# A two-layer graph network: the first layer's gathered rows staged through an edge-ordered table in HBM, and its bin places made tile by tile

### What does this kernel compute?

```
h = maximum(layernorm(x), 0)                       # x: 6250 nodes x 64
z = concatenate([h[src], edge_attr_32])            # 206250 edges, sorted by dst
m = relu(z @ W1 + b1) @ W2 + b2
msum = segment_sum(m, dst);  deg = segment_sum(1, dst)
x = x + gamma * normalize(msum / maximum(deg, 1) + h) + beta      # layer 0
h = maximum(layernorm(x), 0)
q, k, v = h[src] @ wq, h[dst] @ wk, h[dst] @ wv    # 4 heads of 16
e = exp(clip(sum(q * k), -10, 10))
x = x + segment_sum(e / (segment_sum(e, src)[src] + 1e-8) * v, src)   # layer 1
```

### What does the change do?

The rows are no longer gathered window by window but block by block in edge order: 44 blocks of 35 tiles and 4 of 18, 1612 tiles in all instead of 1715. GpSimd gathers a block, SyncE's queue writes it out to `a_rows` in HBM, and each window reads its 4480 rows from there in one transfer once all blocks up to `LAST_BLOCK[n]` are written. The bin places, made before as products of `OH` with widened places (10 operations of 343 elements a window), are made as 70 operations of 49 elements, each a comparison with one per-partition scalar and a product with another, in the loop that makes `S`. TensorE places the edges group by group between the sums and the scatter sums, and ScalarE copies the places out after the relus.

```
+BLOCKS = [WT] * 44 + [18] * 4
+ENDS = [P * sum(BLOCKS[:m + 1]) for m in range(len(BLOCKS))]
+def last_block(n):
+    mean = N_EDGES * P / N_NODES
+    spare = 4.0 * (mean * n * max(NT - n, 0) / NT) ** 0.5
+    return next(m for m, e in enumerate(ENDS) if e >= min(mean * n + WIN + spare, ENDS[-1]))
+LAST_BLOCK = [last_block(n) for n in range(NT)]
...
+    a_rows = nc.dram_tensor("a_rows_by_edge", [ET * P, F], F32).ap()
...
-            link(v.tensor_scalar(t["starts"][:, :], st0[:, :], float(STRIDE), None, ALU.mult))
+            link(v.scalar_tensor_tensor(t["starts"][:, :], st0[:, :], float(STRIDE), most[:, :], ALU.mult, ALU.min))
...
         @block.sync
+            def block_ids_in(m):
+                first, k = ENDS[m] - P * BLOCKS[m], BLOCKS[m]
+                sp.dma_start(block_ids[m % 2][:, 0:k], src[first:ENDS[m]].rearrange("(p k) -> p k", k=k)).then_inc(s_bi[m % 2], 16)
+            def block_out(m):
+                first, k = ENDS[m] - P * BLOCKS[m], BLOCKS[m]
+                sp.wait_ge(s_gb[m % 2], 16 * sum(BLOCKS[m % 2:m + 1:2]))
+                sp.dma_start(a_rows[first:ENDS[m], :].rearrange("(p k) f -> p (k f)", k=k), GB[m % 2][:, 0:k * F]).then_inc(s_gw[m % 2], 16)
+            def window_in(n, start):
...
+            def rows_in(n, start):
+                for o in range(2):
+                    sp.wait_ge(s_gw[o], 16 * ((LAST_BLOCK[n] + 2 - o) // 2))
+                sp.dma_start(G[n % 2][:, :], a_rows[ds(start, WIN), :].rearrange("(p k) f -> p (k f)", k=WT)).then_inc(s_g[n % 2], 16)
+            for m in range(2):
+                block_ids_in(m)
+            for m in range(NB):
+                starts = {n: sp.value_load(t["starts"][0:1, n:n + 1], ...) for n in range(NT) if LAST_BLOCK[n] == m}
+                for n in starts:
+                    if n == min(starts):
+                        window_in(n, starts[n])
+                block_out(m)
+                if m + 2 < NB:
+                    block_ids_in(m + 2)
+                for n in starts:
+                    if n > min(starts):
+                        window_in(n, starts[n])
+                    rows_in(n, starts[n])
...
         @block.gpsimd
-                    for k in range(a * QT, min(b * QT, WT)):
-                        pool.indirect_dma_start(G[s][:, k * F:k * F + F], None, atable,
-                                                bass.IndirectOffsetOnAxis(ids[s][:, 0, k:k + 1], 0)).then_inc(s_g[s][c], 16)
+            def gather(s, half, tiles):
+                pool.wait_ge(s_bi[s], half * 16 + 16)
+                apart(pool, t)
+                if not (isinstance(half, int) and half == 0):
+                    pool.wait_ge(s_gw[s], half * 16)
+                    apart(pool, t)
+                for k in range(tiles):
+                    pool.indirect_dma_start(GB[s][:, k * F:k * F + F], None, atable,
+                                            bass.IndirectOffsetOnAxis(block_ids[s][:, k:k + 1], 0)).then_inc(s_gb[s], 16)
...
         @block.scalar
             def window(n, s):
                 counts(n)
-                placed(n)
                 for g in range(NGR):
                     relu(n, s, g)
+                placed(n)
...
         @block.tensor
-                for k in range(WT):
-                    last = pe.matmul(ppl[:, :], OHv[:, k, :, :].rearrange("p c n -> p (c n)"), RK[:, k, :], start=(k == 0), stop=(k == WT - 1))
-                last.then_inc(s_pl, 1)
+            def placing(n, g):
+                if g == 0:
+                    pe.wait_ge(s_rdy, n + 1)
...
+                for k in range(g * QT, g * QT + tiles(g)):
+                    last = pe.matmul(ppl[:, :], OHv[:, k, :, :].rearrange("p c n -> p (c n)"), RK[:, k, :], start=(k == 0), stop=(k == WT - 1),
+                                     skip_group_check=True)
+                if g == NGR - 1:
+                    last.then_inc(s_pl, 1)
...
-                for c, (a, b) in enumerate(GCH):
-                    if g == a:
-                        pe.wait_ge(s_g[s][c], (half * 16 + 16) * (min(b * QT, WT) - a * QT))
+                if g == 0:
+                    pe.wait_ge(s_g[s], half * 16 + 16)
...
                 for g in range(NGR):
                     sums(n, s, half, g)
                     if g:
+                        placing(n, g - 1)
                         add(n, g - 1)
+                placing(n, NGR - 1)
                 add(n, NGR - 1)
...
         @block.vector
+                v.tensor_tensor(bin32[:, :], hi[:, 0, :], out_of[:, :], ALU.add)
...
                 for k in range(WT):
                     last = v.tensor_scalar(S[:, k, :], t["rowb"][:, :], dl[:, k:k + 1], None, ALU.is_equal)
+                    for c, places in enumerate((slo, dlo)):
+                        v.tensor_scalar(OHv[:, k, c, :], t["rowb"][:, 0:NT], bin32[:, k:k + 1], places[:, k:k + 1], ALU.is_equal, ALU.mult)
                 last.then_inc(s_s, 1)
-                v.wait_ge(s_oh, n + 1)
-                for c, places in enumerate((slo, dlo)):
-                    for a, m in PIECES:
-                        v.tensor_tensor(OHv[:, a:a + m, c, :], OH[:, a:a + m, :], wide(places[:, a:a + m], m, NT), ALU.mult)
```

More of the change, by code:

```diff
@@ L38 @@
 FAR = 8192.0
-GCH = ((0, 2), (2, 4), (4, 6), (6, 9))
+BLOCKS = [WT] * 44 + [18] * 4
+ENDS = [P * sum(BLOCKS[:m + 1]) for m in range(len(BLOCKS))]
 MW = F + 2
-assert sum(RC) == WT and NT % 2 == 1
+assert sum(RC) == WT and NT % 2 == 1 and sum(BLOCKS) == ET
+def last_block(n):
[3 more added lines that the diff above has]
+LAST_BLOCK = [last_block(n) for n in range(NT)]
+BOUND_RUNS = []
+for n in range(NT):
+    if BOUND_RUNS and len(BOUND_RUNS[-1]) > 1 and ENDS[LAST_BLOCK[n]] - ENDS[LAST_BLOCK[n - 1]] == BOUND_RUNS[-1][2]:
+        BOUND_RUNS[-1][1] += 1
+    elif BOUND_RUNS and BOUND_RUNS[-1][1] == 1:
+        BOUND_RUNS[-1][1:] = [2, ENDS[LAST_BLOCK[n]] - ENDS[LAST_BLOCK[n - 1]]]
+    else:
+        BOUND_RUNS.append([n, 1, 0])
 W = F + HEADS
@@ L99, in gnn @@
         prepare(nc, t, x, sampled, w1, b1, w2, b2, gamma, beta, wq, wk, wv, atable)
-        layer0(nc, t, src, dst, edge, atable, id_rows)
+        layer0(nc, t, src, dst, edge, atable, a_rows, id_rows)
         if stop == 2:
@@ L135, in prepare @@
         st0 = sb("starts_f32", [1, NT])
+        most = sb("latest_starts", [1, NT])
         hT = sb("hT", [F + 1, 2, QT * P])
@@ L167, in _ @@
             pool.memset(t["eps"][:, :], LN_EPS).then_inc(s_iota, 1)
+            for n, length, step in BOUND_RUNS:
+                pool.iota(most[:, n:n + length], [[step, length]], base=ENDS[LAST_BLOCK[n]] - WIN, channel_multiplier=0,
+                          allow_small_or_imprecise_dtypes=True).then_inc(s_iota, 1)
         @block.scalar
@@ L209, in _ @@
             v.memset(t["ones"][:, :], 1.0)
-            v.wait_ge(s_iota, 5)
+            v.wait_ge(s_iota, 5 + len(BOUND_RUNS))
             v.tensor_copy(t["rowb"][:, :], t["row"][:, :])
@@ L270, in tiles, with layer0 @@
     return min(QT, WT - g * QT)
-def layer0(nc, t, src, dst, edge, atable, id_rows):
+def layer0(nc, t, src, dst, edge, atable, a_rows, id_rows):
     with ExitStack() as ctx:
@@ L279, in layer0 @@
         eT = [sb(f"edges_turned{n}", [P, WIN]) for n in range(2)]
-        G = [sb(f"gathered{n}", [P, WT * F]) for n in range(2)]
+        block_ids = [sb(f"block_ids{n}", [P, WT], I32) for n in range(2)]
+        GB = [sb(f"gathered{n}", [P, WT * F]) for n in range(2)]
+        G = [sb(f"rows_of_a{n}", [P, WT * F]) for n in range(2)]
         S = sb("scatter", [P, WT, P], BF16)
@@ L286, in layer0 @@
         out_of = sb("out_of_bin", [P, WT])
-        slo = sb("src_from_1", [P, WT], BF16)
-        dlo = sb("dst_from_1", [P, WT], BF16)
+        slo = sb("src_from_1", [P, WT])
+        dlo = sb("dst_from_1", [P, WT])
         bins = sb("bin_of", [P, WT], BF16)
+        bin32 = sb("bin_of_f32", [P, WT])
         OH = sb("bin_onehots", [P, WT, NT], BF16)
@@ L309, in layer0 @@
         s_et = [sem(f"edges_in{n}") for n in range(2)]
-        s_g = [[sem(f"rows_in{n}_{c}") for c in range(len(GCH))] for n in range(2)]
+        s_bi = [sem(f"block_ids_in{n}") for n in range(2)]
+        s_gb = [sem(f"block_gathered{n}") for n in range(2)]
+        s_gw = [sem(f"block_out{n}") for n in range(2)]
+        s_g = [sem(f"rows_in{n}") for n in range(2)]
         s_pl_out = sem("places_out")
@@ L318, in layer0 @@
         by_pair = id_rows.rearrange("(i J) (b c r) -> i (J b) c r", J=NT // UB, b=UB, c=2)
+        NB = len(BLOCKS)
         @block.sync
         def _(sp):
-            for n in range(NT):
+            def block_ids_in(m):
[6 more added lines that the diff above has]
+            def window_in(n, start):
                 s = n % 2
-                start = sp.value_load(t["starts"][0:1, n:n + 1], min_val=0, max_val=N_EDGES)
                 if n >= 2:
                     sp.wait_ge(s_dec, n - 1)
-                    for c in range(len(GCH)):
```

(43 more changed lines are left out.)

### Where does the old version spend its time?

One profiled execution on the slowest core, in us unless ns is written; L12 is line 12 of the kernel. 1 busy time (PEld: TensorE's weight loads), 2 busy tenths in 40 slices (PEclk: granted clock), 3 DMA queues, 4 the chain that ended last, 5 costly groups with the idle time before them and its releaser, 6 DMA issues. The chain is left out here.

```text
span 4046.1 us, 81434 instructions
## 1 busy us (share of the span) xinstructions
PE 2452.7 (61%) x28686; PEld 2020.7 (50%) x28686; DVE 2699.3 (67%) x7882; ACT 818.1 (20%) x2133; POOL 2578.1 (64%) x2415
## 2 busy tenths in 40 slices
PE   4455555555555555555555554577877787777875
PEld 3344433333333433333333344367777777776775
DVE  5556656666666566666666654678777787777876
ACT  1001101000000011010000001333433343333432
POOL 2777777777777777777777771045555555555554
PEclk9666677666666676676666666589999898999998
DMA  4333333333333333333333320143333333333333
GB/s 88 71 72 70 70 70 74 81 77 73 70 70 71 71 71 71 71 75 80 77 71 70 70 47 5 45 152 125 112 115 113 116 124 113 114 114 121 116 114 91
DMA packets 156519, 345.81 MB, mean 85 GB/s; under 512 B 70604, under 2 KB 78572, under 8 KB 149996
## 3 DMA queue, kind: packets, MB, share of 16 engines
q1 hardware_dynamic: 94888, 283.87, 26.1%
q0 software_dynamic: 55008, 56.63, 7.0%
q10 hardware_dynamic: 6372, 1.41, 0.2%
HBM read 329.85 MB, written 11.91 MB: 84 GB/s over the span
## 5 line engine op out<-in xcount | busy, mean ns | idle before, releaser
L349 POOL DMA_INDIRECT gathered<-a_table,ids x1715 | 1846.2, 1076 | 592.2 <-issue 522.3
L992 POOL TENSOR_TENSOR messages<-messages 128x476 f32<-128x476 f32 x343 | 336.7, 982 | 754.5 <-DVE messages L1037 754.5
L530 DVE TENSOR_TENSOR messages<-messages 128x256 f32<-128x256 f32 (+1 forms) x441 | 184.4, 418 | 759.2 <-ACT messages L388 758.3
L916 PE MATMUL kv_up<-qkv_parts,gathers 128*128 128x128 bf16 x7203 | 480.9, 225 | 0.0
L995 POOL TENSOR_TENSOR messages<-messages 128x476 f32<-128x476 f32 x343 | 390.8, 1139 | 62.9 <-POOL messages L992 62.9
L916 PEld LDWEIGHTS kv_up<-qkv_parts,gathers 128*128 128x128 bf16 x7203 | 429.5, 101 | 0.3
L953 ACT COPY scatter<-scatter_turned 128x896 bf16<-128x896 bf16 x343 | 310.9, 906 | 552.4 <-PE scatter_turned L903 552.4
L429 PE MATMUL places<-rank_onehots,bin_places 128*98 128x128 bf16 x1715 | 189.0, 308 | 349.8 <-DVE rank_onehots L523 349.8
L1012 DVE TENSOR_SCALAR gathers<-id_rows_spread,iota_part_from 128x1792 bf16<-128x1792 bf16 x343 | 383.7, 1119 | 23.4 <-DMA id_rows_spread<-id_rows 23.4
L443 PE MATMUL before_relu<-gathered,identity_f 128*128 128x256 f32 (+1 forms) x882 | 305.6, 433 | 153.2 <-DMA gathered<-a_table,ids 153.2
L1037 DVE TENSOR_TENSOR messages<-kv_up,messages 128x448 f32<-128x448 f32 x343 | 214.3, 625 | 255.6 <-ACT messages L965 255.6
(11 more groups left out here) (175 smaller groups left out, 3736.0 us busy)
## 6 DMA issues: line engine op xcount, KB each, us to landing
id_rows_spread<-id_rows SPq DMA_DIRECT2D x343, 448.0 KB, 3.6
edges_turned<-edge SPq DMA_DIRECT2D x196, 560.0 KB
gathered<-a_table,ids POOLq DMA_INDIRECT x1715, 2.4
qkv_table<-qkv_parts SPq DMA_DIRECT2D x1, 7200.0 KB, 25.6
a_table<-a_rows SPq DMA_DIRECT2D x13, 128.0 KB, 1.9
id_rows<-places_kept ACTq DMA_DIRECT2D x98, 12.2 KB
out<-x_nodes SPq DMA_DIRECT2D x1, 1536.0 KB
ids<-src SPq DMA_DIRECT2D x49, 17.5 KB
```

What stands on the lines that cost most here:

```text
L349: pool.indirect_dma_start(G[s][:, k * F:k * F + F], None, atable, bass.IndirectOffsetOnAxis(ids[s][:, 0, k:k + 1], 0)).then_inc(s_g[s][c], 16)
L916: last = pe.matmul(pkv[slot % 2][:, m * 2 * F:(m + 1) * 2 * F], GT[slot % 2][:, m, 1, :], t["qkv"][:, J * UB + m, part, F:3 * F], start=(p ...
L992: pool.tensor_tensor(m[:, :, 1, :], m[:, :, 0, :], top[:, :, 0, :], ALU.subtract).then_inc(s_r1, 1)
```

### How fast was the old version?

| | us |
|---|---|
| median of 3 runs (4048.25 to 4054.19) | 4049.6 |
| the profiled execution, its own time | 4047.9 |
| its span in the profile | 4046.1 |
| layer 0's windows in that span: first decode to last row kept | 71.8 to 2448.4 |
| busy PE / DVE / ACT / POOL over the span | 2452.7 / 2699.3 / 818.1 / 2578.1 |
| granted TensorE clock, mean over the span | 0.767 of full speed |

### Did it help?

Run time went up by 8.3%.

The changed kernel takes 4385.3 us, the median of 3 runs (4384.25 to 4388.37), against 4049.6: a ratio of 1.0828 (95% interval 1.0803 to 1.0852), 336 us slower. In its profiled execution layer 0's windows fill 72.3 to 2786.1 us of a span of 4382.5 (first decoding to last row kept), where before they ended at 2448.4; what follows them takes 1596 us instead of 1598. All of the difference lies in layer 0.

What follows compares the result with a forecast made beforehand. With GpSimd freed, VectorE's serial chain, 47 us a window or a little less, was to bound layer 0: 234 + 47 x 46.6 = 2424 us against 2448, 24 faster, layer 1 untouched. Forecast 4030 us, range 3925 to 4145.

Steps and rivals of the forecast that it cites:

- GpSimd paces the kernel, and the change takes that away: Layer 0: GpSimd's gathers set 48.5 us a window; without the standstill and 103 gathers their stream falls to 42 a window.
- then VectorE's serial chain decides: Layer 0: with GpSimd no longer setting the end, VectorE's serial chain, about 45 us a window before the change, decides.
- a comparison with two scalars takes 0.15 us: New bin-place comparisons on VectorE, 49 elements each: 0.15 us apiece (0.12 to 0.20), 10.5 us for 70 a window.
- the way in which it would fail: VectorE's 70 comparisons: second scalar adds another 0.05 us each, 165 us more, about 4190 us; slower overall had chance 0.39.
- the turn of VectorE's loop costs nothing: VectorE's loop over windows in layer 0: the prediction had no term for the jump back at each turn.
- the chain is 45 - 4.3 + 10.5 - 3.8, "47 us or a little less": VectorE's chain per window: 45 us before, less 4.3 for products, plus 10.5 for comparisons, less 3.8 for placing.
- placing between the groups saves 3 to 4 us a window: Taking the 4 us block of placing matmuls and its latency out of the chain saves 3 to 4 us a window.
- the second window waits for three blocks and its sums end near 234 us: Start of layer 0: three blocks (133 us), a write and a read put its sums about 60 us later than before.
- the added transfers stay hidden: Layer 0: the extra transfers for the table, some 2.2 MB a window, should add no time.

### Why was the prediction wrong?

The prediction was 4030 us, slightly faster, in a range of 3925 to 4145; the kernel took 4385.3 against 4049.6 before.

**The main cause.** Making the bin places tile by tile put 70 small VectorE instructions into each window's serial chain in place of 10 larger ones, and that cost twice: 14.35 us instead of 4.3 of instruction time a window (10.05 more), and a 9.5 us stop of VectorE at each turn of its loop of two windows, whose body they had lengthened. With the products put back and the table in edge order kept, the kernel takes 3952.6 us: on top of the rest the places cost 433 us, and the rest without them saves 98. (Put alone into the kernel before, the new places cost 472.) With VectorE's loop written out the changed kernel takes 4165.2: 220 of the 433 us are the jump back of the loop, the other 212 the instructions themselves. Those 212 are less than 48 windows x 10.05 = 482, because about half of that falls into time in which VectorE had only waited: with the products back GpSimd sets the pace and VectorE waits 11.9 us a window for ScalarE's relus, in the changed kernel 7.1.

**Step: GpSimd paces the kernel, and the change takes that away.** Right. Gathering 1612 instead of 1715 tiles, without the standstill of some 4 us a window beside the products, took the gathers from 1846 us of busy time to 1551 and GpSimd's idle time ahead of them from 592 to 1074. With the products put back a gather takes 4.09 us beside them again, between 300 and 2400 us GpSimd is never idle for more than 0.3 us ahead of a gather, and from the second window's row on a window takes (2353.4 - 238.3) / 47 = 45.0 us, at GpSimd's pace.

**Step: then VectorE's serial chain decides.** Right. In the changed kernel's window near 1000 us VectorE's first split of a relu into its bf16 parts starts without a wait, TensorE waits for no rows between 400 and 2600 us, and writing out VectorE's loop alone takes 220 us off the time.

**Step: a comparison with two scalars takes 0.15 us.** Wrong, the mis-sized term: it takes 0.205. The estimate came from rows with one scalar, 0.16 us at 35 elements and 0.17 at 128; with the second scalar replaced by a constant, which leaves out the product with the place, the same instruction took 0.145 and the kernel 4202.9 us in its one run, 182 less, so one scalar was priced well and the second costs 0.06. 70 x 0.055 x 47 is 181 us. The prediction named this as the way in which it would fail (0.05 us more, 165 us), and put the likeliest case on the cheap side without a row that showed two scalars.

**Step: the turn of VectorE's loop costs nothing.** Wrong: the prediction has no term for it and gives no reason. There are 209 us of idle time at the turns in the trace, 220 in the time of the kernel without the loop. The change adds 61 instructions to a window and so 122 to the loop's body, and one instruction queue moved five packets more for each of 23 turns. The Trainium skill, "Runtime: NRT & Kernel Launch", section "Instruction fetch mechanics", says that a taken branch whose target lies outside the two pages held on the engine forces a fetch of that page before execution goes on. The trace agrees: the gap stands at the loop's turns alone, in all 22 gaps the queue moves a packet between 3.0 and 1.8 us before VectorE goes on, and no gap is left when the loop is written out. The stop is 209 / 22 = 9.5 us. What fills its first microseconds, in which that queue moves nothing, and from which length on a body stops at its turn, these runs don't show.

**Step: the chain is 45 - 4.3 + 10.5 - 3.8, "47 us or a little less".** These terms come to 47.4, but the time was worked out with 46.6. With 47.4 layer 0 would have ended at 234 + 47 x 47.4 = 2462 us, 14 later than before instead of 24 earlier: that the forecast said faster hung on 0.8 us a window that no term gives.

**Step: placing between the groups saves 3 to 4 us a window.** About right, from differences between rows kept from the second window on. The kernel before with the new places alone takes (2919.9 - 179.0) / 47 = 58.3 us a window, less 10.05 for the comparisons and 205 / 47 = 4.4 for the loop 43.9, which also bears out the chain of about 45 before the change. The changed kernel with the loop written out takes (2559.1 - 230.7) / 47 = 49.5, less 10.05 39.5. The difference is 4.4. VectorE's waits for the relus say nearly the same, 10.9 us a window (394.1 in 36 windows) against 7.1 (282.5 in 40). No run changed the placing by itself.

**Step: the second window waits for three blocks and its sums end near 234 us.** Right: its row was kept at 231.0 us, 54 us later than before (176.7). From there 47 windows at the predicted 46.6 us would end at 2421; they took (2786.1 - 231.0) / 47 = 54.4. The 7.8 us more are nearly the two terms above, 70 x 0.055 = 3.9 for the comparisons and 209 / 47 = 4.4 for the loop. That it comes out within half a microsecond is partly luck: the 0.8 us missing from the sum cancel against a chain and a placing that each did a little better than reckoned.

**Step: the added transfers stay hidden.** Right in the steady stretch: TensorE waits 45 us in all for rows, none of it between 400 and 2600 us, where it waited 153 for gathers, and with the same transfers and the products the kernel is faster than before.

### What carries over to other kernels?

Price a small instruction by the distance from its start to the next one's, from a row with the same number of per-partition scalars; if no row has that number, put the dearer case into the likeliest sum, all the more where 70 of them stand on a serial chain. When a change adds instructions to the body of a loop, look for "issue" idle time at the first instruction of a turn and at the packets of the instruction queues: a body that has grown can cost microseconds a turn with no dependency to explain it. And when a paced engine is freed, price the next bound just as carefully: here VectorE's chain stood only some 4 us a window lower (43.9 against 48.5), and the same change raised it by more.

### What did the runs show of the hardware?

- A VectorE comparison of 49 bf16 elements was followed by the next instruction after 0.145 us with one per-partition scalar and a constant, and after 0.205 with two per-partition scalars.
- The turn of VectorE's loop of two windows took 0.16 us with 10 products a window (3.5 us in 22 places) and 9.5 us with 70 comparisons (209 us in 22 places); written out, no gap was left. In each of the 22 long gaps an instruction queue moved a packet between 3.0 and 1.8 us before VectorE went on.
- GpSimd's indirect gather stood still beside the products of 343 elements with two tensor inputs (4.09 us with the products back, 5.19 in the kernel before) and not beside the comparisons of one tensor with scalars, where it took 0.95 us. The Trainium skill, "SBUF — State Buffer", section "SBUF: two separate sides", says that VectorE and GpSimd share one port pair as an exclusive lock: a VectorE instruction in a two-port mode, or with two inputs in SBUF against a GpSimd instruction that reads SBUF, or else the GpSimd instruction, whichever starts first, holds it for its whole length while the other is blocked. The standstill beside the products and its absence beside the comparisons fit that. But one gather stood through most of ten products, not through one, and the one-hots of the same size, also with two inputs, let the gathers go on (0.94 and 0.97 us in the kernel before, while they ran). Why stays open and wasn't tried.
